# Spacing the slab products of a graph kernel over the strips, and turning row sums inside the next strip

**Profiler page.** How to read it: one execution, slowest core, us unless ns; L and a number is a source line. 1 busy time by engine, 2 the same in 40 slices (tenths; PEclk the granted TensorE clock), 3 DMA queues, 4 the chain that set the end, 5 groups by cost and what they waited for, 6 DMA issues and landing times.

```text
span 877.5 us, 7178 instructions; the slowest of 8 cores (864.6 to 877.5 us)
## 1 busy us (share of the span) xinstructions
PE 683.1 (78%) x2812; PEld 247.5 (28%) x2812; DVE 98.5 (11%) x496; ACT 159.9 (18%) x227; POOL 185.9 (21%) x129
## 2 busy tenths in 40 slices
PE   3647877867668578588788697987987999879894
PEld 0112322212122122132232232322322332246642
DVE  1001001001010010010100100101002403011323
ACT  2000311302203113022021030220310343522211
POOL 3000311302203113022022031220312444522212
PEclk9898989999989989889999999999998999989876
DMA  9999999999999999999999999999999799999100
GB/s 284 337 341 328 345 339 340 340 340 339 341 345 336 338 343 349 334 337 340 345 307 320 342 341 345 331 342 341 348 327 309 246 344 344 343 313 310 77 0 15
DMA packets 39288, 271.72 MB, mean 310 GB/s; under 512 B 5648, under 2 KB 5968, under 8 KB 6480
## 3 DMA queue, kind: packets, MB, share of 16 engines
q1 hardware_dynamic: 39248, 271.20, 91.4%
HBM read 270.92 MB, written 0.26 MB: 309 GB/s over the span
## 4 chain that ended last, share of the span: by engine, by line
DMA 56%; PE 37%; DVE 4%; POOL 1%; issue 1%; SPq 0%; ACT 0%; POOLq 0%; ACTq 0%; DVEq 0%
DMA ring<-in_rows 56%; PE ps L444 25%; PE ps L510 3%; PE ps L496 3%; PE ps L501 1%; PE ps L784 1%; DVE xh L596 1%; PE ps L478 1%; PE ps L454 1%; POOL rs L395 1%; PE ps L799 1%; PE ps L794 1%; DVE y L585 1%; PE ps L842 0%; DVE y L577 0%
## 5 line engine op out<-in xcount | busy, mean ns | idle before, releaser
L444 PE MATMUL ps<-ring,xh 128*64 128x512 f32 (+2 forms) x2048 | 504.4, 583 | 149.1 <-DMA ring<-in_rows 147.2
L444 PEld LDWEIGHTS ps<-ring,xh 128*64 128x64 f32 x2048 | 156.8, 145 | 467.3 <-issue 234.9
L403 POOL TENSOR_TENSOR cnt<-cnt,sgn 128x1024 f32<-128x1024 f32 x64 | 151.5, 2367 | 281.1 <-ACT sgn L328 280.8
L328 ACT ACTIVATE sgn<-slab 128x1024 fp32r<-128x1024 f32 x64 | 67.7, 1057 | 357.3 <-issue 165.5
L577 DVE SCALAR_TENSOR_TENSOR y<-ps,xh 128x64 f32<-128x64 f32 x64 | 10.6, 221 | 676.3 <-PE ps L454 676.2
L393 POOL TENSOR_SCALAR rs<-stats 128x4 f32<-128x4 f32 (+3 forms) x17 | 3.3, 196 | 370.5 <-DVE stats L592 370.5
L510 PE MATMUL ps<-slab,xh 128*128 128x512 f32 x160 | 77.4, 607 | 0.0
L331 ACT ACTIVATE junk<-sgn 128x1024 bf16<-128x1024 f32 x64 | 67.7, 1058 | 2.0
L496 PE MATMUL ps<-sgn,parts 128*128 128x512 f32 x112 | 43.7, 474 | 26.3 <-DVE parts L608 26.3
L339 ACT COPY sums_t<-ps 128x512 f32<-128x512 f32 (+2 forms) x16 | 8.5, 533 | 302.4 <-PE ps L444 302.4
L478 PE MATMUL ps<-slab,xh 128*64 128x512 f32 x96 | 56.6, 725 | 5.7 <-DMA slab<-in_slab 5.7
(11 more groups left out here) (101 smaller groups left out, 156.4 us busy)
## 6 DMA issues: line engine op xcount, KB each, us to landing
ring<-in_rows SPq DMA_DIRECT2D x224, 1024.0 KB, 15.1
slab<-in_slab SPq DMA_DIRECT2D x32, 1024.0 KB, 16.2
slab<-in_x SPq DMA_DIRECT2D x4, 512.0 KB, 16.0
out<-slab SPq DMA_DIRECT2D x2, 128.0 KB, 2.0
wie<-in_wie SPq DMA_DIRECT2D x1, 192.0 KB, 15.4
whh<-in_whh SPq DMA_DIRECT2D x1, 96.0 KB, 15.5
wihn<-in_wihn SPq DMA_DIRECT2D x1, 48.0 KB, 15.3
wT<-in_wT SPq DMA_DIRECT2D x1, 32.0 KB, 15.9
```

The lines of the kernel that those rows point to most:

```text
L328: nc.scalar.activation(sgn[:, i % 2, :], slab[:, tile % SLAB, :], ACT.Sign).then_inc(s["sign_ready"], 1)
L403: nc.gpsimd.tensor_tensor(out=cnt[:, :], in0=cnt[:, :], in1=sgn[:, i % 2, :].bitcast(F32), op=ALU.add).then_inc(s["counted"], 1)
L444: ins = mm(acc(block_n)[HI if half else LO, :], xh[:, what, 0:D], ring[:, n % RING, at:at + width], start=first == (n, i), stop=end == (n, ...
```

**Timings so far.**

| what | before |
|---|---|
| time, median of 3 runs (lowest to highest) | 874.21 us (873.74 to 876.25) |
| the profiled execution: time / span of its slowest core | 879.26 / 877.5 us |
| spans of the eight cores | 864.6 to 877.5 us |
| TensorE busy | 683.1 us, 78% |
| DMA queue of the streams, share of 16 engines | 91.4%, 271.20 MB |
| chain that ended last: DMA / TensorE / VectorE | 56% / 37% / 4% |
| TensorE idle before line 496, released by VectorE's parts | 26.3 us in all |
| GpSimd adding signs, line 403 | 151.5 us, 64 times 2367 ns |
| one 1 MB strip, from issue to landing (median) | 15.1 us |

**Computes.**

```python
Ax = adj @ x
outer = 0.01 * sum(x * Ax, axis=1, keepdims=True)
h = layernorm(x + (1.0 - 0.1 * x - outer))              # 8192 x 64

A = adj - diag(diag(adj))                               # 8192 x 8192
node_support = concat([(A > 0) @ h, (A < 0) @ h], axis=1)
edge_output = gru_cell(node_support, h, ...)
edge_support = gat(h, A, A, W_gat, a_gat)               # softmax over a row, then (att * A) @ hw
node_output = gru_cell(edge_support, h, ...)
out = layernorm(h + d * edge_output + d * node_output)  # d = diag(adj)
```

**Patch.** Three edits. (1) The plan asks for a gap of four strips, instead of two, between the products of the slab tiles 0 to 35; a block's tiles come at strips 18, 22, 26, 30 instead of 18, 20, 22, 24, and so on for each block. Slab pairs are loaded at fixed places, three in 16 strips (2, 6 and 10 strips into each block), where their buffer is free by then, instead of evenly. Tiles 36 and on keep their gaps. (2) TensorE turns a finished block's row sums after the first two steps of the next strip, instead of behind that strip. (3) GpSimd, after a block's deviation, waits until VectorE has written that block's low part before it goes on to count signs.

```diff
-LOADED_BY = 176
...
-            self.load_at.append(max(LOADED_BY * q // PAIRS + 1, free))
+            self.load_at.append(max((1, 6, 11)[q] if q < 3 else 16 * (q // 3) + 2 + 4 * (q % 3), free))
             for tile in (2 * q, 2 * q + 1):
                 if tile < EARLY:
-                    follows(tile, 2)
+                    follows(tile, 4 if tile < EARLY - 4 else 2)
...
             nc.gpsimd.tensor_tensor(out=rs[:, 1, 0:w], in0=rs[:, 0, 0:w], in1=b["power"][:, 0:w], op=ALU.pow
                                     ).then_inc(s["rstd"], 1)
+            pool.wait_ge(s["h_low"], g + 1)
...
             for i, (kind, what, half) in enumerate(plan.steps[n]):
+                if i == 2 and n - 1 in plan.ends:
+                    turn_rows(plan.ends.index(n - 1))
                 if kind == "h":
...
             strip(n)
-            if n - 1 in plan.ends:
-                turn_rows(plan.ends.index(n - 1))
             if n == plan.own_at:
                 turn_own_rows()
```

**Estimate beforehand.** The prediction took the kernel, where the change acts, to be bound by its streams at 344 GB/s. Gains of 3.5, 1.5 and 0.5 us summed to 5.5, taken as 5, giving 869.2 us, range 864.0 to 875.0.

**Outcome.** Run time went down by 1.4%.

The changed kernel takes 863.54 us (median of 4 runs, 862.3 to 864.52) against 875.23 us for the kernel before, measured beside it (873.74 to 879.29). The ratio is 0.9856, 95% interval 0.9827 to 0.9885: 12.6 us faster, two and a half times the 5 us forecast, and just outside the range. (The 12.6 us are the ratio applied to the median before; the two medians as they stand differ by 11.7 us.)

A forecast was written before the change was run, and what follows sets the result against it.

The forecast's parts named there:

- The spacing would give back 3.5 us: At 420 to 480 us, tiles every fourth strip recover most of 3.8 us lost, plus 1 us from smaller dips: 3.5 us.
- The earlier turn would take 0.9 us off two or three late waits, 1.5 us: At block ends, turning half a strip earlier cuts each wait 0.9 us; only two or three late ones count: 1.5 us.
- Counts that wait would be worth 0.5 us: Near the end, holding back counts keeps GpSimd off VectorE's normalisation: 0.5 us.
- The stretch 660 to 720 us keeps most of its loss: At 660 to 720 us, 8.9 us lost at 293 GB/s mostly stays, as its tiles lie behind the spaced ones.
- The way to the other side: Thin work lowers TensorE's clock and delayed counts hold up the last blocks' sign passes: about 878 us; slower 0.12.

**Why the prediction was wrong.**

The direction was right, but the three terms of its sum were sized wrongly, and the time came out at 863.5 us where 869.2 with a range of 864.0 to 875.0 was given. That faster came true owes nothing to the largest term: the spacing, forecast at 3.5 of the 5.5 us, gave nothing, and the two small terms gave five times what they were given.

Three words are used below. A block end is where a block's row sums are complete and are turned by TensorE and normalised by VectorE and GpSimd into `h`. The parts are the high and the low part of `h`, which TensorE's sign products wait for. A count is GpSimd's add of one tile's signs, 2.34 us.

**The main cause.** The 12.6 us come from the block ends after 660 us, the last five above all, where TensorE stood waiting for the parts with nothing behind it to make that good. With the earlier turn and the waiting counts applied only from the eleventh block end on, and the old plan kept, the kernel took 12.7 us off (ratio 0.9855, 0.9835 to 0.9876), as much as the whole change (0.9856).

**The spacing would give back 3.5 us.** This step failed: with the spacing alone the ratio is 0.9996 (0.9972 to 1.002). It was sized from a dip in throughput, 322 GB/s against 344. The dip did go, but a part of the regained rate was lost within the next 120 us, and nothing was left in the time. The traces of the slowest cores show the exchange: TensorE spent 11.6 us less on the strips (the granted clock, mean of all cores and runs, was 0.947 instead of 0.926) and waited 12.8 us more for them. Where exactly the rest of the regained rate is lost again was not settled.

**The earlier turn would take 0.9 us off two or three late waits, 1.5 us.** Right mechanism, size off nearly fourfold: the turn alone gave 5.6 us. In the mean of the cores it shortened four late waits, by 0.8, 1.5, 1.8 and 1.1 us, 5.2 us together, which is nearly the whole gain. The term counted too few of them and too little for most.

**Counts that wait would be worth 0.5 us.** This step failed in size more than any other: alone they gave 4.2 us. The forecast took the relief of VectorE for a small one. In fact VectorE's one-tile instruction that writes h took 2.25 us instead of 0.31, because it stood beside a whole 2.34 us count begun 0.14 us ahead of it, and it stood on the path: the sign product begins 0.7 us after its end. With the waiting counts alone the wait for parts behind the 15th end fell from 4.3 to 2.4 us in the mean of the cores, and 2.9 of the 4.1 us that the whole change saves from the 15th to the 16th end come with them. That 2.9 is more than the 1.9 us of the wait; the mean granted clock of the stretch rose with it, from 0.86 to 0.94. The Trainium skill, page "SBUF — State Buffer", section "SBUF: two separate sides", says that VectorE and GpSimd share a pair of ports as an exclusive lock for the whole instruction and that the loser blocks; on VectorE's side it names the instructions that contend, those in a two-port mode, which tensor_scalar can enter, or with two inputs in SBUF. The trace agrees in the order of the ends: VectorE's instruction ended 0.05 us after the count and never ahead of one that had begun before it.

**The stretch 660 to 720 us keeps most of its loss.** This failed too. It was reasoned that its plan is unchanged, which is so; but the plan was not what starved it. At its beginning TensorE waited 3.03 us for the parts, on seven of the eight cores, and on six of these seven it then ran at half clock for some microseconds. Those six took 49.5 to 51.3 us from the 11th to the 12th block end. The two whose clock stayed up took 48.0 and 48.2 us, and one of these had waited the same 3.03 us. So the half clock cost 1.3 us and more there, besides the wait itself. VectorE wrote h in 1.60 us for four tiles instead of 0.98 while GpSimd was taking out diagonals; the waiting counts alone took 0.9 us off the wait (mean of the cores), the earlier turn alone 0.8, both 1.7. With both at this end alone no core fell to half clock there, 660 to 720 us moved 336 GB/s in the mean of the cores instead of 314, and the kernel was 2.2 us faster (ratio 0.9975, 0.9956 to 0.9994). In the traces the stage behind the end is 2.5 us shorter and the next one 1.1 us longer.

**The way to the other side**, lower clocks from work spread thin and counts that hold up the last blocks, did not come. The clock rose. The delayed counts held up nothing at the sign products: in the kernel after TensorE idled 16.7 us before them, of which 16.6 us were for parts.

What the prediction lacked was a look at the last 100 us. Its largest term took the throughput of the streams as the measure of loss; but at 780 us the whole change was ahead by 1.0 MB, 3 us, and it ended 12 us ahead (mean of the cores of the two traces). The narrow blocks at the end, where a block end comes every 13 to 15 us with its full latency, and from about 812 us with hardly a stream beside it, were the place to cost out. The idle time was in the page, 26.3 us, and 10.9 us of it lay after 760 us: TensorE's waits there, kernel before, slowest core (us in all, times, longest),

```profile
PE ps L496 <- DVE parts L608: 10.9, 3, 4.5
```

and with the earlier turn and the waiting counts from the eleventh end on:

```profile
PE ps L501 <- DVE parts L613: 5.3, 3, 3.1
```

In the mean of the cores these late waits fell from 10.7 to 4.3 us, while everything from the 13th block end on (about 764 us) took 10.0 us less. Of the other 3.6 us a part is the half clock that no longer follows the wait behind the 15th end (granted clock 1.00 from there to the 16th, 0.86 before); 1.7 us of them lie after the 16th end and have no cause shown.

**What to carry to other kernels.**

Before sizing an idle time, ask what runs behind it, stage by stage: here TensorE's waits inside the stretch that transfers bound cost nothing that could be measured (26.3 us of waiting in all, of which only those behind the last six block ends counted), while those in the last 100 us cost at least their length, and more where the clock fell behind them (6.4 us less waiting, 10.0 us less time). Smoother work and a higher clock on TensorE, which was not the bottleneck there, turned into waiting for strips, nearly one for one (11.6 us less work, 12.8 us more waiting). And when a short VectorE instruction on the path is seen to end together with a long GpSimd one, try holding the GpSimd work back: here one wait on a semaphore was worth 4.2 us.

**What the runs showed of the hardware.**

- A 128x64 fp32 tensor_scalar of VectorE from SBUF to SBUF took 0.25 to 0.32 us alone in the rows read here, and up to 2.25 us when a 128x1024 GpSimd add (2.34 us) had begun just ahead of it; in the four cases read here it ended 0.05 us after the add. Over all cores of the eight kernels' traces 246 such instructions met an add that had begun before them, and none ended before the add: 157 ended about 0.05 us after it, 89 about 0.27 us after it. In 28 cases the instruction had begun 0.05 to 0.11 us ahead of the add, and it took its 0.25 us. The batch-norm statistics beside such an add kept their 0.23 us (28 cases).
- In the kernel before, TensorE's granted clock fell to half within 4 us behind all 16 waits for parts of 4.0 to 4.5 us, behind six of seven of 3.03 us, behind 13 of 28 of 2.1 to 2.4 us, and behind none of the nine of 1.5 to 2.1 us. Where it was at half (0.50 from 822 to 824 us) a 128x512 product took 1.06 us, and 0.59 us at full clock. The two levels are 1.2 and 2.4 GHz, as the Trainium skill has them in "TensorE: Matmul & The Clock Gate", section "What's actually happening"; the trace agrees with the two levels by the granted clock, 0.50 and 1.00, and the durations stand at a ratio of 1.8.
- A mean clock that rose by 0.021, in the mean of the cores and runs, with the spacing alone, moved the time of this kernel by less than 0.3%.
